# A two-layer attention and expert kernel: first group loaded by token halves, shift transfers issued by ScalarE, order searched again

**Trace summary.** One profiled execution on the slowest core, in us unless ns is written; L12 is line 12 of the kernel. 1 busy time (PEld: TensorE's weight loads), 2 busy tenths in 40 slices (PEclk: granted clock), 3 DMA queues, 4 the chain that ended last, 5 costly groups with the idle time before them and its releaser, 6 DMA issues.

```text
span 711.5 us, 14086 instructions
## 1 busy us (share of the span) xinstructions
PE 616.2 (87%) x4988; PEld 293.0 (41%) x5052; DVE 504.4 (71%) x825; ACT 455.0 (64%) x908; POOL 259.0 (36%) x459
## 2 busy tenths in 40 slices
PE   0687399499988999999999999899999999999983
PEld 0455033245453555444352354432333333346632
DVE  7967588375775546888978978599988898843222
ACT  0463156266646688778766676687777777766781
POOL 5665021314300211687111106791132221116883
PEclk9788579799998999999999999999999999999997
DMA  5057431300551300306230444063331330200002
GB/s 175 0 180 156 125 121 40 68 1 31 139 156 41 71 28 4 95 23 189 75 91 18 81 116 126 2 180 125 71 85 33 80 67 18 53 2 1 1 0 60
DMA packets 33323, 52.09 MB, mean 73 GB/s; under 512 B 5832, under 2 KB 23912, under 8 KB 30696
## 3 DMA queue, kind: packets, MB, share of 16 engines
q1 hardware_dynamic: 31960, 50.74, 26.8%
q10 hardware_dynamic: 1296, 0.46, 0.2%
HBM read 37.29 MB, written 13.63 MB: 72 GB/s over the span
## 4 chain that ended last, share of the span: by engine, by line
PE 56%; DVE 13%; POOL 12%; ACT 6%; issue 6%; DMA 4%; SPq 2%; another core or an unknown queue 0%; POOLq 0%; ACTq 0%; DVEq 0%
PE ps L1319 52%; DVE maxes L1302 5%; ACT probs L1034 3%; DVE sine L1156 2%; POOL gate L550 2%; DMA qop<-shiftT 2%; SPq L736 2%; POOL probs L862 2%; PE ps L1534 1%; DMA F<-in_w 1%; POOL xn L550 1%; PE ps L1373 1%; POOL gate L907 1%; POOL gate L908 1%; POOL x L897 1%
## 5 line engine op out<-in xcount | busy, mean ns | idle before, releaser
L1302 DVE TENSOR_REDUCE maxes<-ps 128x2 f32<-128x1024 f32 (+2 forms) x288 | 338.6, 1220 | 91.1 <-PE ps L1319 89.5
L1034 ACT ACTIVATE probs<-ps 128x512 f32<-128x512 f32 x576 | 305.3, 605 | 110.0 <-PE ps L1319 68.5
L1319 PE MATMUL ps<-qop,kop 128*128 128x512 bf16 (+3 forms) x704 | 163.8, 327 | 22.4 <-DMA qop<-shiftT 9.3
L862 POOL TENSOR_SCALAR_AFFINE_SELECT probs<-probs 128x512 f32<-128x512 f32 (+1 forms) x160 | 83.8, 546 | 249.1 <-ACT probs L1034 249.1
L1319 PE MATMUL ps<-probs,vals 128*9 128x512 f32 (+3 forms) x1536 | 150.1, 493 | 4.9 <-POOL probs L862 3.1
L1319 PE MATMUL ps<-kmx,qmx 32*128 32x128 bf16 (+2 forms) x1280 | 101.9, 269 | 20.6 <-DMA qop<-shiftH 8.9
L1319 PEld LDWEIGHTS ps<-qop,kop 128*128 128x128 bf16 x768 | 60.2, 99 | 110.7 <-ACT probs L1034 50.0
L1319 PEld LDWEIGHTS ps<-kmx,qmx 32*128 32x128 bf16 x1280 | 38.1, 93 | 118.4 <-issue 66.4
L1319 PE MATMUL ps<-F 128*128 128x128 f32 (+2 forms) x640 | 76.9, 283 | 5.4 <-DMA F<-in_w 3.9
L1319 PEld LDWEIGHTS ps<-F 128*128 128x128 f32 (+2 forms) x640 | 69.2, 181 | 20.2 <-issue 16.3
L1319 PEld LDWEIGHTS ps<-probs,vals 128*9 128x9 f32 x1536 | 29.7, 90 | 60.5 <-issue 43.8
(11 more groups left out here) (158 smaller groups left out, 643.4 us busy)
## 6 DMA issues: line engine op xcount, KB each, us to landing
qop<-q_thirds SPq DMA_DIRECT2D x48, 192.0 KB
kop<-k_thirds SPq DMA_DIRECT2D x48, 192.0 KB
qmx<-q_thirds SPq DMA_DIRECT2D x16, 256.0 KB
kmx<-k_thirds SPq DMA_DIRECT2D x16, 256.0 KB
F<-in_w SPq DMA_DIRECT2D x16, 256.0 KB, 5.1
q_thirds<-third SPq DMA_DIRECT2D x8, 384.0 KB, 4.4
k_thirds<-third SPq DMA_DIRECT2D x8, 384.0 KB, 3.8
q_thirds<-third SPq DMA_DIRECT2D x8, 256.0 KB, 3.3
```

What stands on the lines that cost most here:

```text
L862: last = pool.affine_select(where, where, [[0, number], [1, P]], ALU.is_ge, 0.0, base=0, channel_multiplier=-1)
L1034: act.activation(probs[:, u % RING, :], bank(at), ACT.Exp, scale=SCALE).then_inc(s_cells_read, 1)
L1302: dve.tensor_reduce(dst, src, AX.X, ALU.max).then_inc(s_units_read[pair // 2], 1)
L1319: return pe.matmul(out_, lhsT, rhs, start=first, stop=last)
```

**Timings so far.**

| what | value |
|---|---|
| median of 3 runs | 719.22 us (716.24 to 719.84) |
| the profiled execution: its time / its span | 713.31 us / 711.5 us |
| TensorE matmuls busy | 616.2 us (87%) |
| VectorE busy | 504.4 us (71%) |
| ScalarE busy | 455.0 us (64%) |
| GpSimd busy | 259.0 us (36%) |
| packets of the SyncE queue q1 | 26.8% of 16 engines' span |
| chain that ended last, by engine | PE 56%, DVE 13%, POOL 12%, ACT 6%, issue 6%, DMA 4%, SPq 2% |

**Computes.**

```python
xn = _layernorm(x)
q, k, v = split(xn @ Wqkv + bqkv)            # 16 heads of width 8
q, k = rope(q), rope(k)
scores = einsum('bhqd,bhkd->bhqk', q, k) * D ** -0.5
scores = where(causal, scores, -inf)
out = einsum('bhqk,bhkd->bhqd', softmax(scores), v)
s = out @ Wproj + bproj
g = silu(L0_ffn(xn))     # soft mixture: 8 experts x 64 slots, gelu
x = x + s * g
# second layer: the same attention; its ffn has 16 experts, top 2 by gate,
# the top half of the tokens of each expert, gelu, residual, layer norm
```

**Patch.** In groups 0 and 8 `ldmax` and `ldexp` become two parts, one per half of the tokens, and each waits only for the store of its half. The maxima of these groups take a pattern (`HALVES`) in which the first six units need the first half alone. The operand semaphores are split in two. The value sums wait for the values of their own half. The DMA of every shift is issued by ScalarE behind its copy. Constants of the simulation and all offsets in `MORE` are new, so the whole order is.

```diff
+HALVES = [[(2, 0, 256), (3, 0, 256)], DIAGONALS[0], [(1, 0, 128), (3, 256, 128)], [(5, 512, 128), (7, 768, 128)]] + LATER_ROWS
...
+def pattern(n):
+    return HALVES if n in SPLIT else PATTERN
+
+
+def units(n, part=2):
+
+    return 6 if part == 0 else 2 * len(pattern(n))
+
+
+def arrivals(n):
+
+    return n // 2 + 1 + sum(k <= n and k % 2 == n % 2 for k in SPLIT)
...
-HOP, TILING, COLUMN, COLUMN4, LAND, FIRST = 0.2, 0.1, 0.000425, 0.0017, 4.0, 3.0
+HOP, TILING, COLUMN, COLUMN4, LAND, FIRST = 0.2, 0.1, 0.000425, 0.0017, 3.0, 3.0
...
-STAY = {"whole": 27.0, "rows": 57.0, "columns": 20.0, "halves": 10.0, None: 0.0}
+STAY = {"whole": 46.0, "rows": 28.0, "columns": -13.0, "halves": 10.0, None: 0.0}
...
-    "store": (0, "", (("SP", 4.0),)), "ldmax": (0, "", (("SP", 1.3),)), "ldexp": (0, "", (("SP", 4.0),)),
+    "store": (0, "", (("SP", 8.8),)), 
...
+    if kind in ("ldmax", "ldexp"):
+        return 0, "", (("SP", (3.0 if kind == "ldmax" else 6.6) * (1.0 if arg[1] == 2 else 0.5)),)
...
                 elif kind == "ldmax":
-                    n, = arg
+                    n, part = arg
                     L, b, heads = n // NG, n // GB % 2, slice(n % GB * HG, n % GB * HG + HG)
-                    for half in range(2):
+                    for half in (0, 1) if part == 2 else (part,):
                         sp.wait_ge(s_stored[half], STORES * (2 * L + b + 1))
...
+                    some = slice(0, T) if part == 2 else slice(BANK * part, BANK * part + BANK)
+                    for k, (dst, dram, a0) in enumerate(((qmx, q_dram[L], 0), (kmx, k_dram[L], 3))):
+                        sp.dma_start(dst[:, n % 2, some], dram[b, a0:a0 + 4, :, heads, some].rearrange("a d h t -> h (a d) t")
+                                     ).then_inc(s_mload[k if part == 2 else part][n % 2], 16)
...
-                elif kind == "shift":
-                    n, part = arg
-                    sp.wait_ge(s_cells_read, CELL[what] + 1)
-                    if part == 2:
-                        for k in range(2):
-                            sp.dma_start(qop[KR + k:KR + k + 1, n % 2, :, :], shiftT[HG * TB * k:HG * TB * k + HG * TB, :]
-                                         ).then_inc(s_shift_in[k][n % 2], 16)
-                    else:
-                        sp.dma_start(qop[KR:KR + 2, n % 2, :, BANK * part:BANK * part + BANK], shiftH[:, part, :]
-                                     ).then_inc(s_shift_in[part][n % 2], 16)
+                        sp.dma_start(qop[rows_i, r, :, some], q_rows).then_inc(s_xload[0 if part == 2 else part][r], 16)
+                        sp.dma_start(kop[rows_i, r, :, some], k_rows[D * i:D * i + 3 * D]
+                                     ).then_inc(s_xload[1 if part == 2 else part][r], 16)
...
                     if part == 2:
                         act.activation(shiftT[:, :], bank(at)[0:2 * HG * TB, 0:P // 2].bitcast(BF16), ACT.Copy
                                        ).then_inc(s_cells_read, 1)
+                        act.wait_ge(s_cells_read, CELL[what] + 1)
+                        for k in range(2):
+                            act.dma_start(qop[KR + k:KR + k + 1, r, :, :], shiftT[HG * TB * k:HG * TB * k + HG * TB, :]
+                                          ).then_inc(s_shift_in[k][r], 16)
                     else:
                         act.activation(shiftH[:, part, :], bank(at)[0:2 * HG, 0:BANK // 2].bitcast(BF16), ACT.Copy
                                        ).then_inc(s_cells_read, 1)
+                        act.wait_ge(s_cells_read, CELL[what] + 1)
+                        act.dma_start(qop[KR:KR + 2, r, :, BANK * part:BANK * part + BANK], shiftH[:, part, :]
+                                      ).then_inc(s_shift_in[part][r], 16)
...
                     if step == 0:
                         pe.wait_ge(s_clear, 1)
-                        pe.wait_ge(s_cells_read, CELL["v", n // NG, 2 * (n // GB % 2) + 1] + 1)
+                    if step in (0, HALF_END[0] + 1):
+                        pe.wait_ge(s_cells_read, CELL["v", n // NG, 2 * (n // GB % 2) + half] + 1)
```

More of the change, by code:

```diff
@@ L87 @@
 HALF_END = [max(n for n in range(NS) if STEP[n][2] == half) for half in range(2)]
[L90 to L93, removed]
+DIAGONALS = [[(i, P * i, 128) for i in range(first, first + 4)] for first in (0, 4)]
+LATER_ROWS = [[(i, 0, 512)] for i in (4, 5, 6, 7)] + [[(6, 512, 256), (7, 512, 256)], DIAGONALS[1]]
+PATTERN = [[(2, 0, 256), (3, 0, 256)], [(1, 0, 128), (3, 256, 128), (5, 512, 128), (7, 768, 128)], DIAGONALS[0]] + LATER_ROWS
+HALVES = [[(2, 0, 256), (3, 0, 256)], DIAGONALS[0], [(1, 0, 128), (3, 256, 128)], [(5, 512, 128), (7, 768, 128)]] + LATER_ROWS
 SPLIT = (0, 8)
-UNITS_DONE = {0: 6, 1: NM, 2: NM}
 FIRST_UNIT = [0, STEP[HALF_END[0] + 1][0]]
@@ L133 @@
 ENGINES = ("PE", "ACT", "DVE", "POOL", "SP")
+OF_GROUPS = ("max", "exp", "pv", "top", "shift", "halve", "pvout", "out", "mask", "ldmax", "ldexp")
 MORE = {
-    "add": (47, -2), "attT": (-5, -48), "colsum": 13, "comb": 49, "count": -1, "ct": 2, "diag": -80, "disp": 17, "emb": 4,
-    "embT": -18, "embstat": -5, "eo": 2, "es": 16, "exp": (0, 1), "halve": (21, 3), "heads": (-4, 72), "hid": -2,
-    "hid1": -5, "high": (-55, 5), "ldexp": (21, 8), "ldf1": 70, "ldmax": (27, -80), "ldw": 36, "ldwA": -10, "ldwB": 2,
@@ L139 @@
[L139 to L143, removed]
@@ L144 @@
-    "xT": (-11, 8), "xr": 8, "xrT": -12, "z": 1,
+    "add": (159, -76), "attT": (-5, -103), "colsum": 125, "comb": 160, "count": -120, "ct": 160, "diag": -57, "disp": 83,
+    "emb": -120, "embT": 3, "embstat": -120, "eo": 93, "es": 106, "exp": (-43, -70), "halve": (20, -119),
+    "heads": (160, 141), "hid": -26, "hid1": 69, "high": (65, -120, 159), "ldexp": (-56, 160), "ldf1": 113,
+    "ldmax": (-38, 158), "ldw": -12, "ldwA": 101, "ldwB": 5, "left": (-59, -47, -116), "lg": -31, "limit": 61, "ln": -83,
@@ new lines @@
+    "lnroot": -120, "lnstat": 160, "logit": 11, "low": (54, -72, 103), "lt": 44, "mask": (-71, 80), "max": (-33, -24),
+    "middle": (102, 121, -104), "mix": -90, "norm": (97, 9, -84), "offs": -20, "out": (-43, 92), "proj": (68, 117),
+    "pv": (-120, -118), "pvout": (-72, 137), "qk": (-14, 134, 61), "rT": 39, "rden": (10, -117), "res": -30,
+    "root": (-90, 160), "routes": -120, "rs": -95, "shift": (-53, -45), "silu": (-103, 34), "slot": 14, "soft": -95,
+    "stat": (-27, -109, 77), "store": (-110, -50, 160), "sum": (-26, -66, 66), "top": (106, 160), "total": -53,
@@ L145 @@
+    "v": (44, -49, -47), "wg": 41, "xT": (-120, 6, -78), "xr": 150, "xrT": -95, "z": 108,
 }
-OF_GROUPS = ("max", "exp", "pv", "top", "shift", "halve", "pvout", "out", "mask", "ldmax", "ldexp")
 LATER = {"lt": "soft", "lg": "comb"}
@@ L179, in cost @@
     if kind == "max":
-        masks = 2 * COLUMN * BANK + TILING + 0.1 if arg[1] // 2 in DIAGONAL else 0.0
-        return COLUMN * BANK + masks, "D", (("DVE", 1.2),)
+        pieces = pattern(arg[0])[arg[1] // 2]
+        masks = 2 * COLUMN * BANK + TILING + 0.1 if pieces in DIAGONALS else 0.0
+        return COLUMN * sum(w for _, _, w in pieces) + masks, "D", (("DVE", 0.1 + 0.0022 * sum(w for _, _, w in pieces)),)
+    if kind in ("ldmax", "ldexp"):
+        return 0, "", (("SP", (3.0 if kind == "ldmax" else 6.6) * (1.0 if arg[1] == 2 else 0.5)),)
     if kind == "exp":
@@ L301, in needs @@
     if kind == "ldmax":
-        return [("store", n // NG, 2 * (n // GB % 2) + 1), ("store", n // NG, 2 * (n // GB % 2))] + (
-            [("max", n - 2, NM - 1)] if n >= 2 else [])
+        return [("store", n // NG, 2 * (n // GB % 2) + half) for half in ((0, 1) if c == 2 else (c,))] + (
+            [("max", n - 2, units(n - 2) - 1)] if n >= 2 else [])
     if kind == "ldexp":
-        return [("ldmax", n)] + ([("exp", n - 2, NU - 1)] if n >= 2 else [])
+        return [("ldmax", n, c)] + ([("exp", n - 2, NU - 1)] if n >= 2 else [])
     if kind == "max":
-        return [("ldmax", n)] + ([("top", n - 1, parts(n - 1)[-1])] if n and u == 0 else [])
+        return [("ldmax", n, parts(n)[u >= units(n, parts(n)[0])])] + ([("top", n - 1, parts(n - 1)[-1])] if n and u == 0 else [])
     if kind == "top":
-        return [("max", n, UNITS_DONE[c] - 1)] + (of_part("halve", n - 2, c) if n >= 2 else [])
+        return [("max", n, units(n, c) - 1)] + (of_part("halve", n - 2, c) if n >= 2 else [])
     if kind == "halve":
@@ L316, in needs @@
         unit = n * NU + u - RING
-        return ([("ldexp", n)] if u == 0 else []) + (
+        return (of_part("ldexp", n, FIRST_UNIT.index(u)) if u in FIRST_UNIT else []) + (
             of_part("shift", n, FIRST_UNIT.index(u)) if u in FIRST_UNIT else []) + (
@@ L324, in needs @@
         return [("mask", n, u) if STEP[u][4] else ("exp", n, STEP[u][0] + STEP[u][1] - 1)] + (
-            [("v", n // NG, 2 * (n // GB % 2) + k) for k in range(2)] if u == 0 else []) + (
+            [("v", n // NG, 2 * (n // GB % 2) + STEP[u][2])] if start else []) + (
```

(73 more changed lines are left out.)

**After the run.** New time over old: 0.9722, so faster.

The changed kernel takes 696.82 us (median of 4 runs, 694.68 to 697.95) beside 718.83 us for the kernel before (4 runs): a ratio of 0.9722, with a 95% interval of 0.9689 to 0.9754. That is 22.0 us saved. The profiled execution of before (713.31 us) was shorter than all four of these, so the two traces differ by less than the medians: 711.5 us against 696.2 us of span.

The account below looks back on a forecast made before the run. TensorE, busy 616.2 of 711.5 us, was taken to bound the kernel, leaving roughly 95 us of standstill and lowered-clock stretches; 5 + 7 + 2 + 3 - 3 - 1 = 13 us saved of 719.2 gave about 706 us, range 692 to 720.

Parts of the forecast that it names:

- the two largest terms of the sum: Shifts issued by ScalarE: 5 us saved at the first group's stop and 7 us at the second group's.
- the terms put at 3 us and at zero: Half loads of the first group, priced at 3 us saved, and the newly searched order, put at zero.
- The step that ScalarE's issue comes 5.3 us earlier at the first shift: First group: ScalarE issues the shift at about 74.9 us, not 80.17 behind stores of K; 5 us in the sum.
- on a queue of its own the small transfer should take 3 to 6 us: Second group's shift, landing 12 us after issue behind six operand loads: 6 to 9 us back, 7 in the sum.
- The stop of 8.94 us in the first group: TensorE idles until 86.88 us while stores of K hold SyncE's queue; issue by ScalarE can come 5.3 us earlier.
- Half loads priced at 3 us saved and 1 us lost in more issues: First group's maxima start before the second half is stored: 3 us saved; shorter rows and six more issues: 1 us lost.
- The new order, put at zero: Order searched again with changed priorities everywhere; may move several microseconds either way, counted as zero.
- ScalarE's issues: 15 us of issuing, charged at 3 us: ScalarE's DMA issues, 0.7 to 1.2 us a group over 16 groups, each waiting for its own copy: 3 us lost.
- the rival of the prediction: ScalarE delays exponentials by 1.2 us in all 16 groups and the new order opens new stops: 726 us; slower: 0.18.
- The clock: Granted clock 0.59 around the first stop; closing the gap may return part of some 4 us, 2 in the sum.

**Why the prediction was right, and where it was wrong.**

The time (706 us forecast, 696.8 us measured) lay within the range of 692 to 720 us and on the side that was forecast: 22.0 us were saved where a sum of 13 us was forecast. The reasons given mostly failed. That the number came near is largely luck: the two largest terms of the sum are worth nothing in the changed kernel, and the terms put at 3 us and at zero made the saving.

- **Main cause of the outcome.** The saving comes from the half loads together with an order that uses them. With the same order and the same issuer, the kernel that loads the first group of each layer whole took 716.7 us, and the one that loads it by halves 697.1 us. The new order with whole loads took as long as the kernel before (ratio 0.9997), and half loads in the old order took 715.3 us (ratio 0.9946). With both, the operands of the first maxima of the second layer have landed when TensorE comes to them. When only the two early transfers for those maxima were issued behind the second store, TensorE stood for 6.52 us ahead of them, its granted clock was 0.55 in that window, and the kernel took 704.1 us. What else goes with the half loads, their size, the pattern of maxima and the wait for the values by halves, was not taken apart.
- **The step that ScalarE's issue comes 5.3 us earlier at the first shift, and that "on a queue of its own the small transfer should take 3 to 6 us" at the second: 12 of the 13 us.** The first half of this step held only in the old order: with the issuer alone changed, the shift was issued at 75.62 us instead of 80.17 us and the first stop shrank from 8.94 us to 3.67 us. The second half is the step that failed, and no row stood behind its 3 to 6 us. With the issuer alone changed the second group's shift landed 11.2 us after its issue instead of 12.4, and the stop shrank by 1.1 us, from 9.27 to 8.17, and not by 7. In the changed kernel this shift is issued 0.03 us after its copy ended and lands 9.8 us after its issue, with six operand loads issued between 142.06 and 144.4 us still in flight; on SyncE's queue, in the same order, it lands after 12.9 us. A shared queue also had a use that the prediction did not see: it put the shift ahead of the next loads. With an issuer each, in the old order, the load issued at 428.48 us overtook the shift issued at 429.66 us, and TensorE stood 4.45 us where it had not. As a whole the step was worth nothing: the issuer alone took the old kernel to 723.6 us, 1.0% more than before, and in the new order SyncE and ScalarE as issuer give the same time (697.1 and 696.8 us).
- **The stop of 8.94 us in the first group.** It did go, but in the changed kernel it goes with either issuer. The shift is ready 14 us later than before, TensorE has expert matmuls to do meanwhile, and the stores ahead of it take 3 us of SyncE's queue and no longer 12.72.
- **Half loads priced at 3 us saved and 1 us lost in more issues.** The term was too small, and the mechanism named, maxima that start before the second half is stored, did not happen in either layer. In the first layer the maxima even start later than before (62.83 us against 61.30 us), and the early half serves by taking bytes out of the later burst: some 6 us. In the second layer the stores of the second half are issued by 331.5 us and the maxima start at 339.32 us, so they start behind the stores there too; but the first half's operands are no longer behind those stores and the loads that follow them, and the maxima start without a stop: some 12 us. Together with the new order they gave 19.6 us.
- **The new order, put at zero.** By itself it was zero (716.7 us against 717.0 us). As a partner of the half loads it was not: they save 4 us in the old order and 19.6 us in the new one. A sum of separate terms could not show that.
- **ScalarE's issues: 15 us of issuing, charged at 3 us.** The cost is real, and was too small. The issues take 21.8 us in the changed kernel; on SyncE, before the change, they took 18.9 us. In the new order, ScalarE as issuer put the kernel 6.2 us ahead by the start of the second layer, as two stops for a shift were shorter, and lost all of it again over the seven shifts behind: at one of them, issued for 1.96 us, the exponentials behind it waited until the issue ended, and the lead fell from 5.3 us to 3.3 us. This is in part the rival of the prediction, exponentials late by 1.2 us in each group. In the old order one such delay, of 1.97 us, led to a stop of 2.50 us and a granted clock of 0.57 behind it, and some 4 us were lost there.
- **The clock.** The granted clock in the window from 80 to 100 us rose from 0.59 to 1.00, as TensorE no longer stood still ahead of it. The two levels are 2.4 and 1.2 GHz. Between 60 and 100 us TensorE is busy 24.47 us before and 36.46 us after. This is not time won by itself: the new order with whole loads has 30.49 us busy there at a clock of 0.94, and took as long as the kernel before.

What stays open: which items of the new order make room for the half loads, and how the 19.6 us divide between the early start of the loads, their size and the pattern of maxima.

**What to carry to other kernels.**

A transfer started earlier saves time only if the order has work that needs it alone; look for the first instruction that reads the early half, and for the wait ahead of it, before pricing the split. Moving a small transfer to another issuer takes away its wait for the issue, and not its wait behind the bytes in flight; it costs the new issuer the time of the issue, which counts if that engine feeds the one that limits; and it gives up the ordering that one queue gave, so look at which loads will now overtake it. When a change has a structure and a searched order, write the order out as a list and cross the two (old and new program, old and new order): priorities carried to another program (731.6 and 760.0 us here) measure how well they fit and not what the order is worth.

**What the runs showed of the hardware.**

- A transfer of 8 KB, half of a group's shift, lands 1.8 us after its issue at the least and 13.0 us at the most on SyncE's queue, and after 1.8 to 11.2 us on ScalarE's. The landings above 8 us come with several loads of 192 or 256 KB issued within 5 us ahead of it. In one and the same order, with the same six loads ahead, ScalarE's queue brought 12.4 us down to 11.2, and in another order 12.9 us down to 9.8. The Trainium skill, "DMA: Bandwidth & Descriptors", section "Queues, rings and completion order", says that the increment that ends a transfer is a strongly ordered write: it lands only after every earlier write of that DMA engine, across its queues. That would let a small transfer on a queue of its own wait for the loads ahead of it; the 9.8 and 11.2 us agree with it, and no run here tells it from sheer sharing of bandwidth.
- Issuing costs the issuer its time. The two transfers of a shift took ScalarE 1.2 to 2.2 us to issue, and its next instruction stood 1.97 us for them once.
- Issuing a DMA is not always short. Four stores of K, some 3 us of SyncE's queue when the queue is idle, took 12.72 us behind twelve operand loads in the kernel before, and 8.44 us in the new order with whole loads. In both cases the shift stood behind them on the queue and was issued only when they had been.
